# Shifted-window attention block: the even and odd channel statistics of all token columns merged by five VectorE instructions over the row

## The edit

For each column the deviation step called one `bn_aggr`, and then two instructions over all columns. Now the two halves of the statistics are merged by five instructions over all columns of the step, reading the six numbers with a stride: the difference of the two means, the sum of the two squared deviations with C times epsilon, a quarter of the squared difference, the negated mean, and the variance. Two waits of VectorE on its own results stand between them, where there was one. The planned length of the first norm's deviation goes from 900 to 950 ns.

```diff
--- before.py
+++ after.py
@@ -62,7 +62,7 @@
 
 
 STEPS = {
-    "statistics_1": ("dve", 4, 520, 18446), "deviation_1": ("dve", 1, 900, -32136),
+    "statistics_1": ("dve", 4, 520, 18446), "deviation_1": ("dve", 1, 950, -32136),
     "inverse_1": ("pool", 1, 1300, -48600),
     "normalise_1": ("pool", 4, 970, 2820),
     "to_channels_1": ("pe", 3, 340, 57865),
@@ -328,7 +328,7 @@
 
         xtok = [sb(f"xtok{i}", [TG, NPAIR, 2 * C]) for i in range(TOK_TILES)]
         xs = [sb(f"xs{i}", [128, 3, T]) for i in range(X_TILES)]
-        stats1, mv1 = sb("stats1", [128, 2 * NPAIR, 6]), sb("mv1", [128, 2 * NPAIR, 2])
+        stats1, parts1 = sb("stats1", [128, 2 * NPAIR, 6]), sb("parts1", [128, 3, 8])
         var1, less1 = sb("var1", [128, 8]), sb("less1", [128, 8])
         rstd1, shift1 = sb("rstd1", [128, 8]), sb("shift1", [128, 8])
 
@@ -356,7 +356,7 @@
 
         oa_hi, oa_lo = ([sb(f"{n}{i}", [128, T], f16) for i in range(2)] for n in ("oa_hi", "oa_lo"))
         o3 = [sb(f"o3_{i}", [128, T], f16) for i in range(2)]
-        stats2, mv2 = sb("stats2", [128, 2 * NPAIR, 6]), sb("mv2", [128, 2 * NPAIR, 2])
+        stats2, parts2 = sb("stats2", [128, 2 * NPAIR, 6]), sb("parts2", [128, 3, 8])
         var2, less2 = sb("var2", [128, 8]), sb("less2", [128, 8])
         rstd2, shift2 = sb("rstd2", [128, 8]), sb("shift2", [128, 8])
 
@@ -387,7 +387,7 @@
         x_loaded = [sem(f"x_loaded{i}") for i in range(X_TILES)]
 
         stat1_chain, stat2_chain = sem("stat1_chain"), sem("stat2_chain")
-        aggr1, aggr2 = sem("aggr1"), sem("aggr2")
+        halves_apart, halves_squared = sem("halves_apart"), sem("halves_squared")
         var1_ready, var2_ready = sem("var1_ready"), sem("var2_ready")
         power1, power2 = sem("power1"), sem("power2")
         rstd1_ready, rstd2_ready = sem("rstd1_ready"), sem("rstd2_ready")
@@ -1035,28 +1035,36 @@
                                         bank("yt", g, u)[0:TG, C * par:C * par + C])
                 last.then_inc(stat2_chain, 1)
 
-            def deviation(cols, stats, mv, var, less, aggr, ready, s):
-
-                for i in range(cols.start, cols.stop):
-                    last = dve.bn_aggr(mv[0:TG, i, :], stats[0:TG, i, :])
-                last.then_inc(aggr, 1)
-                dve.wait_ge(aggr, s + 1)
-                dve.tensor_scalar(var[0:TG, cols], mv[0:TG, cols, 1], EPS, None, ALU.add)
-                dve.tensor_scalar(less[0:TG, cols], mv[0:TG, cols, 0], -1.0, None, ALU.mult
-                                  ).then_inc(ready, 1)
+            merged = [0]
+
+            def deviation(cols, stats, parts, var, less, ready):
+
+                merged[0] += 1
+                mean_even, mean_odd = stats[0:TG, cols, 1], stats[0:TG, cols, 4]
+                apart, within, between = (parts[0:TG, n, cols] for n in range(3))
+                dve.tensor_tensor(apart, mean_even, mean_odd, ALU.subtract).then_inc(halves_apart, 1)
+                dve.scalar_tensor_tensor(within, stats[0:TG, cols, 2], C * EPS, stats[0:TG, cols, 5],
+                                         ALU.add, ALU.add)
+                dve.wait_ge(halves_apart, merged[0])
+                dve.scalar_tensor_tensor(between, apart, 0.25, apart, ALU.mult, ALU.mult
+                                         ).then_inc(halves_squared, 1)
+                dve.scalar_tensor_tensor(less[0:TG, cols], apart, 0.5, mean_even, ALU.mult,
+                                         ALU.subtract)
+                dve.wait_ge(halves_squared, merged[0])
+                dve.scalar_tensor_tensor(var[0:TG, cols], within, 1.0 / C, between, ALU.mult,
+                                         ALU.add).then_inc(ready, 1)
 
             def deviation_1(t, i):
 
                 dve.wait_ge(stat1_chain, NPAIR * t + NPAIR)
                 wait(dve, rstd1_ready, t)
-                deviation(slice(0, 2 * NPAIR), stats1, mv1, var1, less1, aggr1, var1_ready, t)
+                deviation(slice(0, 2 * NPAIR), stats1, parts1, var1, less1, var1_ready)
 
             def deviation_2(u, h):
 
                 dve.wait_ge(stat2_chain, NPAIR * u + 2 * h + 2)
                 wait(dve, rstd2_ready, 2 * (u - 1) + h + 1)
-                deviation(slice(4 * h, 4 * h + 4), stats2, mv2, var2, less2, aggr2, var2_ready,
-                          2 * u + h)
+                deviation(slice(4 * h, 4 * h + 4), stats2, parts2, var2, less2, var2_ready)
 
             def probs_lo(u, i):
```

## The program it belongs to

```python
def _ln(x, g, b):
    mu = x.mean(-1, keepdims=True)
    var = ((x - mu) ** 2).mean(-1, keepdims=True)
    return (x - mu) * jax.lax.rsqrt(var + EPS) * g + b
...
xn = _ln(x, norm1_g, norm1_b)
xw = windows(jnp.roll(xn, (-SHIFT, -SHIFT), axis=(1, 2)))          # windows of 49 tokens
q, k, v = split(xw @ qkv_w.T + qkv_b)
attn = softmax(q * SCALE @ k.T + rpb + mask)
x = shortcut + roll_back((attn @ v) @ proj_w.T + proj_b)
h = _ln(x, norm2_g, norm2_b)
h = gelu(h @ fc1_w.T + fc1_b, approximate=False) @ fc2_w.T + fc2_b
return transpose(x + h, (0, 3, 1, 2))
```

## The kernel as it stood

| quantity | value |
|---|---|
| time, median of 2 runs | 452.3 us (450.78 to 453.83) |
| profiled execution | 453.25 us |
| its span, slowest core | 451.5 us |
| spans of the cores | 442.6 to 451.5 us |
| PE busy | 385.0 us (85%) |
| DVE busy | 353.1 us (78%), 926 instructions |
| ACT busy | 300.5 us (67%) |
| POOL busy | 280.6 us (62%) |
| chain that ended last | DVE 35%, PE 34%, ACT 12%, issue 9%, POOL 7%, DMA 2% |

### One profiled run, no edit

How to read it: one execution, slowest core, us unless ns; L and a number is a source line. 1 busy time by engine, 2 the same in 40 slices (tenths; PEclk the granted TensorE clock), 3 DMA queues, 4 the chain that set the end, 5 groups by cost and what they waited for, 6 DMA issues and landing times.

```text
span 451.5 us, 12721 instructions; the slowest of 8 cores (442.6 to 451.5 us)
## 1 busy us (share of the span) xinstructions
PE 385.0 (85%) x4720; PEld 240.4 (53%) x4720; DVE 353.1 (78%) x926; ACT 300.5 (67%) x639; POOL 280.6 (62%) x349
## 2 busy tenths in 40 slices
PE   4986288396989889897989889897989898899996
PEld 1855256263566446563656446563665556565543
DVE  4499999989589968999589967999489948981701
ACT  0445293588747985687956976678847897488491
POOL 5876930756877675666947566576527289337671
PEclk9596599678899999898998989899989999999999
DMA  7941000100010200111010300011000200001011
GB/s 184 313 155 44 13 1 4 55 1 0 3 36 22 107 3 4 55 66 44 3 56 1 107 3 4 1 55 54 3 4 0 100 10 4 2 3 54 1 53 55
DMA packets 5515, 18.97 MB, mean 42 GB/s; under 512 B 704, under 2 KB 2112, under 8 KB 5456
## 3 DMA queue, kind: packets, MB, share of 16 engines
q1 hardware_dynamic: 4496, 14.15, 9.6%
q10 hardware_dynamic: 960, 4.02, 3.0%
HBM read 13.35 MB, written 4.82 MB: 40 GB/s over the span
## 4 chain that ended last, share of the span: by engine, by line
DVE 35%; PE 34%; ACT 12%; issue 9%; POOL 7%; DMA 2%; ACTq 0%; SPq 0%; DVEq 0%; POOLq 0%
PE ps L563 11%; PE ps L787 8%; DVE turned L1067 7%; DVE q_heads L1152 6%; PE ps L559 5%; ACT gelu L931 4%; ACT h_hi L931 4%; DVE row_sum L1193 2%; POOL h_lo L1308 2%; DMA stage_b<-in_w_b 2%; DVE stats L1034 2%; DVE logits L1174 2%; PE ps L613 2%; PE ps L571 2%; POOL rstd L1259 2%
## 5 line engine op out<-in xcount | busy, mean ns | idle before, releaser
L1308 POOL TENSOR_TENSOR h_lo<-gelu,h_hi 128x392 f16<-128x392 f32 x96 | 89.1, 935 | 58.0 <-ACT h_hi L931 56.5
L1067 DVE TENSOR_TENSOR turned<-ps,turned 64x294 f16<-64x294 f32 x128 | 59.0, 461 | 29.1 <-ACT turned L853 27.0
L931 ACT ACTIVATE gelu<-ps,bias 128x392 f32<-128x392 f32 x96 | 60.4, 629 | 19.8 <-PE ps L563 19.7
L1259 POOL TENSOR_TENSOR rstd<-var,power_sb 98x4 f32<-98x4 f32 (+1 forms) x24 | 30.1, 1253 | 60.1 <-DVE less L1045 60.0
L931 ACT ACTIVATE h_hi<-ps,bias 128x392 f16<-128x392 f32 x96 | 60.9, 634 | 0.0
L853 ACT CAST turned<-ps 64x294 f16<-64x294 f32 x128 | 51.7, 404 | 11.4 <-PE ps L709 9.7
L1315 POOL TENSOR_TENSOR logits<-logits,row_max 128x392 f32<-128x392 f32 x48 | 40.3, 858 | 24.4 <-DVE row_max L1185 24.2
L787 PE MATMUL ps<-h_hi,w_hi 128*128 128x392 f16 (+1 forms) x192 | 50.0, 343 | 1.1 <-POOL h_lo L1308 0.8
L787 PE MATMUL ps<-h_lo,w_hi 128*128 128x392 f16 (+1 forms) x192 | 49.6, 340 | 0.0
L787 PE MATMUL ps<-h_hi,w_lo 128*128 128x392 f16 (+1 forms) x192 | 49.4, 339 | 0.0
L1324 POOL TENSOR_TENSOR probs<-expd,row_inv 128x392 f32<-128x392 f32 x48 | 39.6, 844 | 15.6 <-DVE row_inv L1198 12.6
(11 more groups left out here) (147 smaller groups left out, 1031.9 us busy)
## 6 DMA issues: line engine op xcount, KB each, us to landing
xs<-in_x_win SPq DMA_DIRECT2D x8, 588.0 KB, 3.9
out_dram<-xs SPq DMA_DIRECT2D x7, 588.0 KB, 2.8
xtok<-in_x_tok ACTq DMA_DIRECT2D x6, 588.0 KB
xtok<-in_x_tok SPq DMA_DIRECT2D x2, 588.0 KB
score_bias<-in_mask SPq DMA_DIRECT2D x3, 392.0 KB, 11.3
out_dram<-xs SPq DMA_DIRECT2D x3, 196.0 KB, 1.9
stage<-in_w_fc SPq DMA_DIRECT2D x1, 576.0 KB, 14.9
stage_a<-in_w_a SPq DMA_DIRECT2D x1, 480.0 KB, 11.3
```

Source lines behind the costliest of these rows:

```text
L931: act.activation(tile, bank("f", i, m)[:, 0:T], ACT.Gelu, bias=bias[:, BF1 + j:BF1 + j + 1], scale=1.0 / W_SCALE).then_inc(done, 1)
L1067: last = dve.tensor_tensor(pt_lo_sb[par][rows, g, :, b], by_head(bank("pt", i, u)[rows]), pt_hi_sb[par][rows, g, :, b], ALU.subtract)
L1259: pool.tensor_tensor(rstd[0:TG, cols], var[0:TG, cols], power_sb[0:TG, cols], ALU.pow).then_inc(chain, 1)
L1308: pool.tensor_tensor(h_lo[par][:, j, :], gelu[:, i % HT, :], h_hi[par][:, j, :], ALU.subtract).then_inc(low_done, 1)
```

## Measured

Run time went up by 4.5%.

| | before | changed |
|---|---|---|
| time, median | 452.3 us (450.78 to 453.83, 2 runs) | 472.76 us (470.73 to 480.22, 11 runs) |
| profiled execution | 453.25 us | 474.21 us |
| its span | 451.5 us | 472.4 us |
| TensorE busy, idle (span less busy), slowest core | 385.0, 66.5 us | 390.9, 81.5 us |
| VectorE busy | 353.1 us | 356.6 us |

The kernel became slower: the ratio of the changed kernel's runs to ten of the kernel before, taken beside them, is 1.0446, 95% interval 1.0413 to 1.048.

The account below looks back on a forecast made before the run. No one engine was taken to bound the kernel (VectorE busy 78%, TensorE 85%, waits passing between them). Taking 1.8 us off 452.3 gave 450.5 us, between 444.5 and 457.0; the planned length's term had an open sign.

Parts of the forecast that it names:

- the planned length is a knob which can swap steps on any engine: Planned length 950 instead of 900 ns: moves every later planned VectorE time by 50 ns; larger than the sum, sign open.
- the sum: Path gains: two eight-column deviations at 0.34 us, ten four-column at 0.07, a little from freer VectorE; 1.8 us off 452.3.
- the strongest loss: In seven turns a step like the three projections, 1.51 us, goes ahead of the chain's: 10.6 us, giving 461 us.
- the five instructions take 0.57 us from start to end: Merge in the deviation: starts at 0, 0.08, 0.20, 0.28, 0.40 us, end at 0.57, same for four and eight columns.
- VectorE gets 4.1 us back: VectorE's deviations: 0.35 us back in each of 8 over eight columns, 0.08 in 16 over four; 4.1 us in all.
- 1.8 us of it lie on the path: On the chain of waits: 1.4 us from deviations, plus a little lent by a freer VectorE, 1.8 us together.

## Review

### Why the prediction was wrong

The main cause of the 4.5% is the order of the steps on four engines, with the PSUM banks that come with it. `plan()` sets both from the table of planned lengths, and the 950 instead of 900 ns changed them; the five merged instructions have no measurable part in it. With the length put back to 900, and one wait added for this order, the merged kernel took 0.9975 of the time before (0.9934 to 1.0015). With the aggregates kept and the length alone at 950 it took 473.47 us, as the changed kernel does (470.7 to 474.2 us undisturbed). With the aggregates kept and 50 ns added in the second of a core's eight turns only, the cores of an undisturbed die took 468.0 to 473.2 us, against 442.6 to 451.5 before. Order and banks were not varied apart.

Point by point:

- **That the planned length is a knob which can swap steps on any engine, and outweighs the sum.** Right, and the step after it failed: the prediction left the sign of this term open, put it at nothing in its sum without a reason, and so came to 450.5 us, with 0.08 for slower by over 2% and a top of 457. The term measured about 20 us. Its direction could have been asked: `plan()` returns its own end, and for the two lengths that is 399.2 and 416.7 us, a ratio of 1.044, where the chip gave 1.0446. It is no time of the chip, and that the ratios agree so closely may be luck. But it would have told that the order changes, and which way; for the two other rearranged kernels that ran it gives 416.4 and 416.1 us, and both were slower too.
- **That the strongest loss is 10.6 us, one step of 1.51 us ahead of the chain's in each of seven turns.** Missed by half. The loss is about 20 us, and it isn't one late piece a turn. In the new order the perceptron's hidden layer starts on TensorE behind both halves of the next turn's attention probabilities. Ahead of its share of the hidden layer (the low f16 parts) GpSimd idles 10.98 us in a middle turn where it idled 3.46, and 77.7 us over the whole run where it was 56.5. ScalarE's activations then come in one piece and hold up the next turn's queries: VectorE waits 21.3 us for the third query tile where it waited 0.4. TensorE idles 15.0 us more and is busy 5.9 us more for the same matmuls. A part of the busy time goes with its clock: the mean granted clock fell from 0.920 to 0.895. In one place of the changed kernel TensorE stood idle for 2.03 us up to 188.61 and for 0.82 up to 189.96. The granted clock was 1.00 from 186 to 188 us, the upper level of 2.4 GHz, and 0.50 from 190 to 196, the lower of 1.2, while TensorE worked without a gap; in the microsecond behind it was 0.99. Matmuls of 392 columns start 0.33 us apart at the lower level and 0.17 at the upper, as the lines of its timeline across the change show:

```profile
195.53 0.53 PE L787 MATMUL ps<-h_lo,w_hi 128*128 128x392 f16 x1
195.86 0.41 PE L787 MATMUL ps<-h_hi,w_lo 128*128 128x392 f16 x1
196.11 0.33 PE L787 MATMUL ps<-h_hi,w_hi 128*128 128x392 f16 x1
196.28 0.33 PE L787 MATMUL ps<-h_lo,w_hi 128*128 128x392 f16 x1
```

- **That the five instructions take 0.57 us from start to end, for four or eight columns.** Right where GpSimd leaves VectorE alone: 0.57 to 0.58 for eight, 0.54 to 0.56 for four. Wrong beside a busy GpSimd: mostly 1.2 to 2.0 us in the changed kernel, and up to 4.12 with the merge in the old order.
- **That VectorE gets 4.1 us back.** The wrong sign. A deviation is the step that makes variance and negated mean from the statistics. Added up from the first start to the last end of each of the 24, VectorE spent 18.8 us on them before and 23.2 with the merge in the old order; in the new order it was 19.7 with the aggregates and 20.5 with the merge, where undisturbed merges would take about 13.4. The aggregate never paid this: its 128 instructions lasted 146 to 183 ns in the kernel before, also while GpSimd worked. The instruction behind it, which adds epsilon, paid now and then: 0.74 us instead of 0.17 at the worst on the slowest core.
- **That 1.8 us of it lie on the path.** Not shown. With the order held the ratio is 0.9975, and its interval holds both 1.8 us and nothing. In a middle turn the long merge does not delay the power, GpSimd's next use of the variance, which stands behind the low parts in GpSimd's own order and starts 4.7 us after the variance is written.

What stays open: which of the exchanged steps costs how much. Putting the hidden layer behind the second half of the probabilities gave about the same idle stretch (10.97 us; 10.98 to 12.19 on the undisturbed die) and 464.3 to 471.0 us on an undisturbed die, but with it the plan went over into nearly the whole order of the changed kernel.

### What to carry to other kernels

Where a program plans its own order from a table of lengths, a changed length is a change of schedule. Compare the two orders and the plans' ends first, and time the schedule apart from the arithmetic: here the one was worth 4.5% and the other nothing measurable. A plan can jump, and the real length need not be the best one to plan with: `plan()` ends at 398.5 to 399.3 us with 625 to 900 ns in the table, but at 416.4 with 925, and at 413.2 with 575, which is about what the merge takes undisturbed. These are the plan's own figures; on the chip only 900 and 950 ran. When counting what small VectorE instructions give back, look at what GpSimd does beside them.

### What the hardware showed

A VectorE instruction with two operands in SBUF can be held up by GpSimd's work. With the five merged ones, instructions of 0.15 to 0.17 us lasted about 0.9 us beside runs of GpSimd subtractions of 0.90 to 0.95 us each, and one lasted 3.53 us, over several of them, until the run ended. The aggregate, with one operand, was not stretched at all. But one operand alone is no safeguard: in the kernel before, the instruction behind the aggregates, which adds epsilon, lasted 0.74 us instead of 0.17 and ended with GpSimd's run (419.28 against 419.25):

```profile
418.54 0.74 DVE L1044 TENSOR_SCALAR var<-mv 98x4 f32<-98x4 f32 x1
```

```profile
415.45 3.80 POOL L1308 TENSOR_TENSOR h_lo<-gelu,h_hi 128x392 f16<-128x392 f32 x4
```

The Trainium skill says in "SBUF — State Buffer", section "Who interferes with whom", that a VectorE instruction with two SBUF inputs contends with a GpSimd instruction that reads SBUF, and in "SBUF: two separate sides" that whichever starts first holds the shared port pair for its whole instruction. The trace agrees with the first (0.17 to 0.91 us, one GpSimd instruction long). The 3.53 us show that VectorE need not get its turn after the first GpSimd instruction.
